# A node table of query and state alone, and the value projection as a matmul in the loop

## What was changed

The table row loses its value column and is 2 x 64 float32, 512 bytes. The attention matmul reads the state in place of the value, so it gives the attended state. ScalarE copies that from PSUM to a tile avT at the start of its step; after the seed matmuls TensorE multiplies avT by a block-diagonal matrix of the folded value and output weight, into the same bank of PSUM; and VectorE's h2 waits for that. In the setup the diagonal matrix is built in place of the table's third column.

```diff
-ROW = 3 * D
+ROW = 2 * D
...
+        avT = sb("avT", [P, 2, 512])
...
+        vo_diag = sb("vo_diag", [P, P])
...
                     mm = pe.transpose(ps[:, bank, p * P:(p + 1) * P],
-                                      gathered[:, s.slot(0, RING), lo:lo + 2 * ROW - 2:3], ident[:, :])
+                                      gathered[:, s.slot(0, RING), lo:lo + 2 * ROW - 1:2], ident[:, :])
...
-                            lo = (2 * p + h) * ROW + 2
+                            lo = (2 * p + h) * ROW + 1
                             mm = pe.matmul(ps[D * h:D * h + D, B_AV, p * P:(p + 1) * P],
-                                           gathered[:, s.slot(L_ATTEND, RING), lo:lo + ROW - 2:3],
+                                           gathered[:, s.slot(L_ATTEND, RING), lo:lo + ROW - 1:2],
...
                     mm.then_inc(seed_ps, 1)
+                if s.has(L_ATTEND):
+                    wait(pe, av_sb, s.octet(L_ATTEND - 1))
+                    pe.matmul(ps[:, B_AV, :], vo_diag[:, :], avT[:, s.slot(L_ATTEND, 2), :], start=True, stop=True
+                              ).then_inc(vo_ps, 1)
                 if s.has(L_FF):
...
             def step(s):
+                if s.has(L_ATTEND):
+                    act.wait_ge(av_ps, s.octet(L_ATTEND - 1))
+                    wait(act, vo_ps, s.octet(L_ATTEND + 1))
+                    copy(avT[:, s.slot(L_ATTEND, 2), :], ps[:, B_AV, :]).then_inc(av_sb, 1)
...
-            V.tensor_scalar(wtab[:, 0:ROW:3], ps[:, 3, 2 * D:3 * D], D ** -0.5, None, ALU.mult)
-            weights_done(V.tensor_copy(wtab[:, 2:ROW:3], ps[:, 3, 3 * D:4 * D]), 3)
+            V.tensor_scalar(wtab[:, 0:ROW:2], ps[:, 3, 2 * D:3 * D], D ** -0.5, None, ALU.mult)
+            V.tensor_copy(vo_diag[0:D, 0:D], ps[0:D, 3, 3 * D:4 * D])
+            weights_done(V.tensor_copy(vo_diag[D:P, D:P], ps[D:P, 3, 3 * D:4 * D]), 3)
...
                 if s.has(L_H2):
-                    wait(dve, av_ps, s.octet(L_H2 - 1))
+                    wait(dve, vo_ps, s.octet(L_H2 - 1))
```

More of the change, by code:

```diff
@@ L329, in gnn_kernel @@
         av_ps = sem("av_ps")
+        av_sb = sem("av_sb")
+        vo_ps = sem("vo_ps")
         h2_sb = sem("h2_sb")
@@ L561, in _ @@
             pe.matmul(ps[0:D, 4, 0:D], wraw[:, 0:D], wlinT, start=True, stop=True).then_inc(w_tab_pe, 1)
-            pe.matmul(ps[0:D, 4, D:2 * D], wraw[:, 2 * D:3 * D], wlinT, start=True, stop=True).then_inc(w_tab_pe, 1)
+            pe.transpose(ps[0:D, 4, D:2 * D], wraw[:, 2 * D:3 * D], ident[0:D, 0:D]).then_inc(w_tab_pe, 1)
             pe.wait_ge(w_tab, 2)
@@ L845, in _ @@
             V.memset(ff_diag[:, :], 0.0)
+            V.memset(vo_diag[:, :], 0.0)
             V.memset(pma_diag[:, :], 0.0).then_inc(dve_zero, 1)
@@ L876, in _ @@
             dve.wait_ge(w_first, 16 * len(FIRST_LOADS))
-            V.tensor_copy(wtab[:, 1:ROW:3], wlin[:, :])
+            V.tensor_copy(wtab[:, 1:ROW:2], wlin[:, :])
             dve.wait_ge(w_tab_pe, 2)
```

## What the kernel has to compute

```python
h = x @ w_lin + b_lin
dense = h[edge_src]          # per node, up to 32 rows; mask marks the slots in use
...
def _mab(x, y, in_w, in_b, out_w, out_b, ff_w, ff_b, y_mask=None):
    q = x @ in_w[:, :d] + in_b[:d]
    k = y @ in_w[:, d:2 * d] + in_b[d:2 * d]
    v = y @ in_w[:, 2 * d:] + in_b[2 * d:]
    s = einsum('bqd,bkd->bqk', q, k) / sqrt(d)
    s = where(y_mask[:, None, :], s, -inf)
    a = softmax(s)
    o = einsum('bqk,bkd->bqd', a, v) @ out_w + out_b
    h = o + x
    return h + relu(h @ ff_w + ff_b)
...
xb = _mab(dense, dense, enc_..., mask)
xp = relu(xb @ pma_lin_w + pma_lin_b)
```

## Where the time went without the edit

| | before |
|---|---|
| time, median of 3 (lowest to highest) | 5666.78 us (5658.33 to 5674.09) |
| the profiled execution: its own time / span of its trace | 5660.87 us / 5659.0 us |
| TensorE matmul / weight load busy | 3713.5 us (66%) / 2282.3 us (40%) |
| VectorE busy | 3069.6 us (54%) |
| ScalarE busy | 1611.3 us (28%) |
| GpSimd busy | 3058.2 us (54%) |
| bytes moved | 368.55 MB, mean 65 GB/s |
| mean granted TensorE clock | 0.781 of full speed |

### One profiled run, no edit

The page is one execution under the profiler, slowest core; times in us unless marked ns, Lnnn a source line. Parts: engine busy times, 40 slices in busy tenths (PEclk is TensorE's granted clock), DMA queues, the critical chain, the costliest instruction groups (busy, mean ns, idle before and its releaser), DMA issues. The chain is left out here.

```text
span 5659.0 us, 87354 instructions
## 1 busy us (share of the span) xinstructions
PE 3713.5 (66%) x30724; PEld 2282.3 (40%) x30724; DVE 3069.6 (54%) x7088; ACT 1611.3 (28%) x2990; POOL 3058.2 (54%) x3236
## 2 busy tenths in 40 slices
PE   3566667666666666666676666666666666666666
PEld 2343334344334344344444444443434444444443
DVE  3455555555555555555555555555555555555665
ACT  1222223222222222222222222322322222222322
POOL 4455555555555555555555555555555555555651
PEclk6677877787778787887777777777877777878877
DMA  5122222222222222222222222222222222222220
GB/s 169 53 64 66 62 62 64 64 62 64 62 64 62 64 63 64 62 65 61 63 64 62 65 63 62 67 61 64 64 63 64 64 62 65 62 64 63 74 75 17
DMA packets 170667, 368.55 MB, mean 65 GB/s; under 512 B 56189, under 2 KB 109093, under 8 KB 170229
## 3 DMA queue, kind: packets, MB, share of 16 engines
q0 software_dynamic: 158032, 342.73, 21.5%
q1 hardware_dynamic: 11877, 19.76, 1.0%
q10 hardware_dynamic: 320, 0.10, 0.0%
HBM read 349.58 MB, written 16.32 MB: 65 GB/s over the span
## 5 line engine op out<-in xcount | busy, mean ns | idle before, releaser
L545 POOL DMA_INDIRECT gathered<-node_table,idx x3125 | 2960.6, 947 | 2384.1 <-PE ps L649 1088.3
L1029 DVE SCALAR_TENSOR_TENSOR h<-ps,cols,hT 128x512 f32<-128x512 f32 x391 | 293.6, 751 | 1771.4 <-PE ps L649 1341.3
L688 PE MATMUL ps<-h,ff_diag 128*128 128x512 f32 x782 | 525.9, 759 | 302.4 <-DVE h L1029 297.8
L738 PE MATMUL ps<-h_apart,qT 128*32 128x64 f32 x12544 | 405.3, 248 | 484.6 <-issue 409.9
L759 ACT ACTIVATE xp_rows<-ps 128x512 f32<-128x512 f32 x391 | 233.4, 597 | 1474.4 <-PE ps L673 969.1
L804 ACT ACTIVATE qT<-ps,cols 128x512 f32<-128x512 f32 x391 | 267.6, 684 | 1233.4 <-PE ps L637 725.9
L649 PE MATMUL ps<-probs_diag,gathered 128*64 128x128 f32 x6256 | 557.0, 334 | 93.6 <-issue 91.0
L637 PE MATMUL ps<-ident,gathered 128*128 128x128 f32 x3128 | 580.8, 343 | 26.6 <-DMA gathered<-node_table,idx 17.5
L637 PEld LDWEIGHTS ps<-ident,gathered 128*128 128x128 f32 x3128 | 481.9, 207 | 240.8 <-issue 224.4
L738 PEld LDWEIGHTS ps<-h_apart,qT 128*32 128x32 f32 x12544 | 283.8, 125 | 685.9 <-issue 681.1
L1171 DVE STREAM_TRANSPOSE probs_diag<-probs 32x512 f32<-32x512 f32 x784 | 548.9, 700 | 18.4
(11 more groups left out here) (195 smaller groups left out, 3719.1 us busy)
## 6 DMA issues: line engine op xcount, KB each, us to landing
gathered<-node_table,idx POOLq DMA_INDIRECT x3125
node_table<-gathered SPq DMA_DIRECT2D x24, 384.0 KB, 2.6
out_rows<-rows SPq DMA_DIRECT2D x5, 416.0 KB
win_table<-in_dst SPq DMA_DIRECT2D x1, 1716.0 KB
win_table<-in_src SPq DMA_DIRECT2D x1, 1716.0 KB
windows<-win_table,win_idx POOLq DMA_INDIRECT x94
rows<-in_x SPq DMA_DIRECT2D x2, 640.0 KB, 5.0
rows<-in_x SPq DMA_DIRECT2D x1, 768.0 KB, 7.0
```

The costliest lines, as they stand in the source:

```text
L545: pool.indirect_dma_start(out=gathered[:, s.slot(0, RING), t * ROW:(t + 1) * ROW], out_offset=None, in_=table, in_offset=bass.IndirectOffs ...
L688: pe.matmul(ps[:, B_FF, :], ff_diag[:, :], h2[:, s.slot(L_FF, 2), :], start=True, stop=True).then_inc(ff_ps, 1)
L738: mm = pe.matmul(ps[DEG * q:DEG * q + DEG, B_S + o, 2 * DEG * p:2 * DEG * (p + 1)], qT[:, s.slot(L_SCORES - o, 4), lo:lo + DEG], h_apart[: ...
L1029: V.scalar_tensor_tensor(h2[:, s.slot(L_H2, 2), :], ps[:, B_AV, :], c_("bo1", P), hT[:, s.slot(L_H2, RING), :], ALU.add, ALU.add).then_inc ...
```

## Forecast, written ahead of the run

The prediction took the chain between TensorE and its neighbours as the bound: 1.9 us for each of 391 octets, 743 us on 5667, less a few us of setup, gave 6400 us, range 6130 to 6620 us.

## On the chip

Slower: a run takes 3.8% more time than it did.

The changed kernel takes 5880.97 us (median of 8 runs, 5868.13 to 5905.55) against 5666.64 us before: a ratio of 1.038, 95% interval 1.0361 to 1.0398. That is slower by 214 us, or 0.55 us for each of the 391 octets.

What follows compares the result with a forecast made beforehand.

Steps and rivals of the forecast that it cites:

- What the change adds: Between seed and feed-forward matmuls: value matmul 1.12 us, h2 0.75, handovers about 0.05 and 0.14, some 2.06 us later; ScalarE's copy hidden.
- the rest of each step follows from it, so little is absorbed: In every loop step, 1.9 us of the added 2.06 remains; for 391 octets that is 743 us on 5667.
- the first sentence: The loop runs at the pace of a chain between TensorE and its neighbours, not of the gathers; transposes idled 26.6 us.
- The way to a better time that the prediction named: One third fewer gather bytes close up TensorE's small matmuls by 2 us an octet, about 5650 us; chance faster 0.05, within 0.3% 0.03.

## Looking back

### Why the prediction was right in its direction and wrong in its size

The forecast was 6400 us, 733 us more than before. Its sign was right: the change is slower. Its size was three and a half times the measured 214 us.

The main cause of the measured outcome: the change adds 2.3 us an octet to TensorE's chain, but that chain alone does not set the pace. GpSimd issues the gathers of an octet as a train of eight, and of the matmuls that run more than some 5 us into a train many have their results out late, the attention's only when the train is over. Part of the longer chain is covered by that wait, and part is paid back because the change moves the scores stage out of it. With four gathers an octet instead of eight in both kernels, the changed one took 5462.24 us and the other 4570.88 us: 891 us apart, 2.28 us an octet, which is the whole of the added chain (2.31 us in the mean by the trace). With all eight they are 214 us apart. Put the other way, halving the gathers gives back 1098 us in the kernel before and 419 us in the changed one: the change lost 679 us less to the gathers, about three quarters of what it adds.

Point by point:

- **What the change adds** was sized nearly right: value matmul, h2 and two handovers, forecast at 2.06 us between the seed matmuls and the feed-forward matmul. The trace after shows 2.07 us in a step at full clock, 3.01 at half, and 2.31 in the mean of all octets. ScalarE's copy is hidden under the seed matmuls in the first octet of a pair, as forecast. In the second it is not: it waits for the attention's late result, and TensorE waits for work of ScalarE that comes behind it.
- **The step that failed is "the rest of each step follows from it, so little is absorbed"**, 1.9 us taken of the 2.06. Measured, 0.55 us an octet is left. From the first octet of a pair to the second it is 12.20 us before and 12.21 after: 9.7 us from the first gather's start to the last one's end, 1.7 us until the attention's result is out, and some 0.8 us until GpSimd issues again. The chain grew inside that and does not lengthen it. What it displaces comes after: from the second attention's result to the feed-forward matmul the time grew from about 1 us to 7.34 and 4.65 us. But most of that came back in the stages that follow, so that from the second octet to the next pair it is 14.82 us before and 15.50 after (no pooling between), 17.21 and 18.81 (with it).
- **Behind it stood the first sentence, that the gathers do not set the pace.** It was read from TensorE's idle time before the matmuls that read a gathered tile, 26.6 us in the whole run. That row only says that the data were there in time. The effect of the gathers stood in other rows: h2's idle time with the releaser "remote", 4.38 us in the octet shown, and GpSimd's own wait for the attention, about 2.5 us after every second train, 460 us in all.
- **The way to a better time that the prediction named**, fewer bytes relieving a contention so that TensorE's small matmuls close up, was half right. They did close up, from 5.5 to 1.1 us in the scores stage once in four octets. But the bytes did not do it: with the narrow row alone, without the added chain, the kernel took 1.0034 times the time before and the stage stayed at 5.5 us; with the wide row put back under the changed kernel it took 5918.97 us and the stage stayed at 1.1 us. So the chain closes it up, and the traces show how: the stage now starts after the end of the train.
- **The clock**, which the prediction left out. The mean granted clock rose from 0.781 to 0.847. It is not what keeps the first octet of a pair at 12.2 us: that distance is made up of GpSimd's issuing and the wait for the end of it, as said above. In the second distances the next pair's attention took 1.12 us in place of 2.00 (no pooling) and 1.28 in place of 1.55 (with it), and the rows show an attention of 1.98 us at a clock of 0.50 and of 1.10 us at 1.00; so some 0.9 us of the first of these distances is the clock's. The rest of its share was not taken apart. The two kernels with half the gathers differ in clock too, 0.844 and 0.876.

The gathers' hold is shown by three runs. With the gathers of every second octet held back until the scores were done, so that two trains ran on end, the second attention's result came 17.6 us after its modelled end and the kernel took 6988.54 us. With half the gathers the first distance of a pair fell from 12.2 to 6.6 us in the octet looked at. And in the kernel with the narrow row alone, with TensorE reading a tile that no gather writes, the lateness stayed (h2 1.8 us after the train, 6.3 us after the attention's modelled end) and the time was 1.0035 times that before, as with the narrow row alone (1.0034).

Still open is by what path a gather in flight holds TensorE, and why the hold starts only some 5 us into a train. It is not a conflict over the tile being written, as the last run shows, nor a matter of row width. Fetching of instructions does not explain it either: of 192 late attentions in the trace of before, 12 have a packet of the instruction queues between modelled end and result. Whether GpSimd's issuing or the transfers themselves do it was not tried; half the gathers takes away half of both. The trace does not tell the two apart: the last packets of a train of eight end 0.4 us before the attention's result in the median, but 1.65 us before it where two trains run on end.

### What to carry to other kernels

An engine's idle time before it reads a transfer's data says whether the data were late, not whether the transfers slow the engine. Before the cost of a longer chain is multiplied by the number of steps, look for a distance that repeats to a tenth of a microsecond and equals a train of issues. Under such a floor added work does not lengthen the distance, as the 12.2 us here did not move; look then for the work that it displaces, behind the floor. Where a consumer starts long after its producer's modelled end and the releaser is unnamed, line its start up with what other engines finish just before it.

### What the runs showed of the hardware

More than some 5 us into a train of GpSimd's indirect gathers, TensorE's results can be held until the train is over; earlier in the train they are not (1433 of 1441 completions within 0.3 us of the modelled end in the first 5 us, all 187 attentions after that late). In the kernel before, the second attention of a pair has its modelled end at 2999.94 and its reader starts at 3006.15, 1.72 us after the last gather's end; in the changed kernel it is 1.68 us, with 768-byte rows in that kernel 1.65, with 512-byte rows and no added chain 1.73, and with TensorE reading another tile 1.80. With two trains on end it is 3.05 us, 17.6 us after the modelled end.

The Trainium skill, page "Perfetto Trace Analysis", section "Tensor Engine Instruction (MATMUL, LD_WEIGHTS)", says that the end the profiler gives for a matmul is an estimate from its size, and that the semaphore is raised only once PSUM has taken the last bytes. The trace agrees: readers that wait only for the attention start up to 6.3 us after that end with one train, and at once without one (2993.83 modelled end, 2993.88 start of h2).

The Trainium skill, page "SBUF — State Buffer", section "SBUF: two separate sides", says that the engines' ports and the DMA's ports cannot contend with each other. No run here shows where the gathers and TensorE meet, so none speaks for or against that sentence about the ports. Gathers and matmuls do not run side by side freely in this kernel all the same, as the 12.2 us of the first distances and the run with half the gathers show.
